# Self attention in 32-row and 32-column tiles, one batch per round, its jobs in one ring of three banks

## What was changed

Scores are matmuls of 32 rows by 32 rows, four tiles of the array at a time, from a single copy of the scaled queries. Values have the 32 value columns as weights and write the transposed output straight to 32 rows of PSUM each, so that the transposes of the output go; in their place the reciprocals of the row sums are spread over 512 columns and transposed. All 16 scores of a batch are written to four banks before the first maximum. All other jobs, the four transposes of numerators among them, take three banks in turn (`Ring`, already used by the first attention). The norms run one batch further ahead. The removed functions stand in the listing above.

```diff
-        Qb, KT1, V1, Pr1, PT1, xh1, xTq, xTy, On1, OT1, y0, xb1, xh3, xs1 = carve(
-            work[:, 0:8960], (P, 4, 4, S), (P, 4, S), (S, 512), (S, 2, 4 * S), (S, 2, 4 * S), (S, C), (P, CB, S),
-            (P, CB, S), (S, 512), (P, 4, S), (S, C), (S, C), (S, C), (S, C))
+        Q1, KT1, V1, Pr1, PT1, xh1, xTq, xTy, OT1, Rs1, y0, xb1, xh3, xs1 = carve(
+            work[:, 0:8960], (P, 4, S), (P, 4, S), (S, 512), (S, 4, 4, S), (S, 4, 4, S), (S, C), (P, CB, S), (P, CB, S),
+            (P, 4, S), (P, 512), (S, C), (S, C), (S, C), (S, C))
+        RT1 = Rs1[:, 0:4 * S].rearrange("p (c s) -> p c s", c=4)
...
+        u_xt, u_xtv, u_qp, u_q, u_kp, u_k, u_vp, u_v = c("xt"), c("xtv"), c("qp", 2), c("q", 2), c("kp"), c("k"), c("vp"), c("v")
+        u_s, u_mx, u_e, u_tr, u_pt, u_pv = c("s"), c("mx", 2), c("e", H), c("tr", 4), c("pt", 4), c("pv")
+        u_rcp, u_ro, u_rv, u_on, u_li, u_xo, u_ht, u_htv = (c(x) for x in ("rcp", "ro", "rv", "on", "li", "xo", "ht", "htv"))
+
+        def u_scores(b):
+
+            te.wait_ge(*u_q(b))
+            te.wait_ge(*u_k(b))
+            if u_e.due(b - 1):
+                te.wait_ge(*u_e(b - 1))
+            for c_ in range(4):
+                for r in range(4):
+                    ins = te.matmul(psS[0:S, r, c_ * S:(c_ + 1) * S], Q1[32 * r:32 * r + 32, c_, :],
+                                    KT1[32 * r:32 * r + 32, c_, :], start=True, stop=True)
             ins.then_inc(u_s.sem, 1)
 
-        def u_max(b, g):
-            ve.wait_ge(*u_s(b, g + 1))
-            ve.tensor_reduce(nmax[:, 4 * g:4 * g + 4], psS[0:S, g % 2, 0:4 * S].rearrange("p (h s) -> p h s", h=4),
+        def u_max(b, half):
+            ve.wait_ge(*u_s(b))
+            ve.tensor_reduce(nmax[:, 8 * half:8 * half + 8].rearrange("p (r c) -> p r c", r=2),
+                             psS[0:S, 2 * half:2 * half + 2, 0:4 * S].rearrange("p r (c s) -> p r c s", c=4),
                              AX.X, ALU.max, negate=True).then_inc(u_mx.sem, 1)
 
...
+        def u_exp(b, r):
+            ae.wait_ge(*u_mx(b, r // 2 + 1))
+            if u_tr.due(b - 1):
+                ae.wait_ge(*u_tr(b - 1))
+            for c_ in range(4):
+                ae.activation(Pr1[:, r, c_, :], psS[0:S, r, c_ * S:(c_ + 1) * S], ACT.Exp,
+                              bias=nmax[:, 4 * r + c_:4 * r + c_ + 1],
+                              accum_out=sums[:, bass.ds(b * H + 4 * c_ + r, 1)]).then_inc(u_e.sem, 1)
+
+        def u_transpose(b, r, bank):
+            te.wait_ge(*u_e(b, 4 * r + 4))
+            for c_ in range(4):
+                ins = te.transpose(bank[0:S, c_ * S:(c_ + 1) * S], Pr1[:, r, c_, :], ident[0:S, 0:S])
             ins.then_inc(u_tr.sem, 1)
 
...
+        def u_mask(b, r, bank):
+            ve.wait_ge(*u_tr(b, r + 1))
+            if u_pv.due(b - 1):
+                ve.wait_ge(*u_pv(b - 1))
+            ve.tensor_tensor(PT1[:, r, :, :], bank[0:S, 0:4 * S].rearrange("p (c s) -> p c s", c=4),
                              k["after"][0:S, :].unsqueeze(1).broadcast_to([S, 4, S]), ALU.mult).then_inc(u_pt.sem, 1)
 
...
+        def u_values(b):
+
+            te.wait_ge(*u_pt(b))
+            te.wait_ge(*u_v(b))
+            if u_on.due(b - 1):
+                te.wait_ge(*u_on(b - 1))
+            for c_ in range(4):
+                for r in range(4):
+                    at_ = P * c_ + 32 * r
+                    ins = te.matmul(psO[32 * r:32 * r + 32, c_ * S:(c_ + 1) * S], V1[:, at_:at_ + 32], PT1[:, r, c_, :],
+                                    start=True, stop=True)
             ins.then_inc(u_pv.sem, 1)
 
         def u_recip(b):
+
             ve.wait_ge(*u_e(b))
             if u_on.due(b - 1):
                 ve.wait_ge(*u_on(b - 1))
-            ve.reciprocal(rsum[:, :], sums[:, bass.ds(b * H, H)]).then_inc(u_rcp.sem, 1)
+            ve.reciprocal(Rs1[0:S, :].rearrange("p (h d) -> p h d", h=H),
+                          sums[:, bass.ds(b * H, H)].unsqueeze(2).broadcast_to([S, H, 32])).then_inc(u_rcp.sem, 1)
+
+        def u_rtr(b, bank):
+            te.wait_ge(*u_rcp(b))
+            transpose_blocks(Rs1[0:S, :], 4, S, bank).then_inc(u_ro.sem, 1)
+
+        def u_rcopy(b, bank):
+
+            ae.wait_ge(*u_ro(b))
+            ae.activation(RT1, psum_rows(4, S, bank), ACT.Copy).then_inc(u_rv.sem, 1)
 
         def u_divide(b):
-            ve.wait_ge(*u_rcp(b))
+            ve.wait_ge(*u_rv(b))
             ve.wait_ge(*u_pv(b))
-            if u_ot.due(b - 1):
-                ve.wait_ge(*u_ot(b - 1))
-            ve.tensor_tensor(On1.rearrange("p (h d) -> p h d", h=H), psO[0:S, :].rearrange("p (h d) -> p h d", h=H),
-                             rsum[:, :].unsqueeze(2).broadcast_to([S, H, 32]), ALU.mult).then_inc(u_on.sem, 1)
+            if u_li.due(b - 1):
+                ve.wait_ge(*u_li(b - 1))
+            ve.tensor_tensor(OT1, psO[:, 0:4 * S].rearrange("p (c s) -> p c s", c=4), RT1, ALU.mult).then_inc(u_on.sem, 1)
 
...
-        def u_qkproj(b, bank, g):
+        def project_rows(w, x, chunks, bank):
+            for i, g in enumerate(chunks):
+                for cb in range(CB):
+                    ins = te.matmul(bank[:, i * S:(i + 1) * S], w[:, cb, XH(g)], x[:, cb, :], start=cb == 0, stop=cb == CB - 1)
+            return ins
+
+        def u_qproj(b, half, bank):
             te.wait_ge(*u_xtv(b))
...
+            project_rows(wq1, xTq, (2 * half, 2 * half + 1), bank).then_inc(u_qp.sem, 1)
+
+        def u_kproj(b, bank):
+            te.wait_ge(*u_xtv(b))
+            project_rows(wk1, xTy, range(4), bank).then_inc(u_kp.sem, 1)
+
+        def u_qcopy(b, half, bank):
+            ve.wait_ge(*u_qp(b, half + 1))
+            if u_s.due(b - 1):
+                ve.wait_ge(*u_s(b - 1))
+            ve.tensor_scalar(Q1[:, 2 * half:2 * half + 2, :], psum_rows(2, S, bank), 32.0 ** -0.5,
+                             None, ALU.mult).then_inc(u_q.sem, 1)
+
+        def u_kcopy(b, bank):
+            ae.wait_ge(*u_kp(b))
+            if u_s.due(b - 1):
+                ae.wait_ge(*u_s(b - 1))
+            ae.activation(KT1, psum_rows(4, S, bank), ACT.Copy).then_inc(u_k.sem, 1)
...
+        ring1 = Ring(li=(-1, u_xo, 1), t0=(0, u_pt, 1), q0=(1, u_q, 1), t1=(0, u_pt, 2), q1=(1, u_q, 2), t2=(0, u_pt, 3),
+                     k=(1, u_k, 1), t3=(0, u_pt, 4), r=(0, u_rv, 1), h=(-1, u_htv, 1), v=(1, u_v, 1), x=(2, u_xtv, 1))
+        li1 = project_out(OT1, a1_li1, u_on, u_li)
         add_li1 = add_out(u_li, r1, u_xo)
...
         def a1_tensor(it):
+            if has(it - 1):
+                u_values(it - 1)
+            if has(it):
+                u_scores(it)
+            if has(it - 1):
+                li1(it - 1, ring1.place("li", it - 1))
+            if has(it):
+                u_transpose(it, 0, ring1.place("t0", it))
+            if has(it + 1):
+                u_qproj(it + 1, 0, ring1.place("q0", it + 1))
+            if has(it):
+                u_transpose(it, 1, ring1.place("t1", it))
+            if has(it + 1):
+                u_qproj(it + 1, 1, ring1.place("q1", it + 1))
+            if has(it):
+                u_transpose(it, 2, ring1.place("t2", it))
+            if has(it + 1):
+                u_kproj(it + 1, ring1.place("k", it + 1))
+            if has(it):
+                u_transpose(it, 3, ring1.place("t3", it))
+                u_rtr(it, ring1.place("r", it))
+            if has(it - 1):
+                transpose_h1(it - 1, ring1.place("h", it - 1))
+            if has(it + 1):
+                u_vproj(it + 1, ring1.place("v", it + 1))
+            if has(it + 2):
+                u_xtr(it + 2, ring1.place("x", it + 2))
...
         def a1_scalar(it):
+            if has(it):
+                u_vcopy(it, ring1.bank("v"))
+                for r in range(4):
+                    u_exp(it, r)
+            if has(it + 1):
+                u_kcopy(it + 1, ring1.bank("k"))
+            if has(it):
+                u_rcopy(it, ring1.bank("r"))
+            if has(it - 1):
+                copy_h1(it - 1, ring1.bank("h"))
+            if has(it + 2):
+                u_xcopy(it + 2, ring1.bank("x"))
...
         def a1_vector(it):
+            if has(it + 3):
+                combine(it + 3)
+            if has(it - 1):
+                u_divide(it - 1)
+            if has(it):
+                u_max(it, 0)
+            if has(it + 3):
+                ve.wait_ge(*c_cmb(it + 3))
+                nA.statistics(it + 3, X[:, it + 3, :])
+            if has(it - 1):
+                add_li1(it - 1, ring1.bank("li"))
+            if has(it + 3):
+                if nB.c_xh.due(it + 2):
+                    ve.wait_ge(*nB.c_xh(it + 2))
+                nA.apply(it + 3, X[:, it + 3, :], y0)
+            if has(it):
+                u_max(it, 1)
+            if has(it):
+                u_mask(it, 0, ring1.bank("t0"))
+            if has(it + 1):
+                u_qcopy(it + 1, 0, ring1.bank("q0"))
+            if has(it - 1):
+                ve.wait_ge(*u_xo(it - 1))
```

(137 more changed lines are left out.)

## The program it belongs to

```python
def _mha(x, y, ...):
    xn = _ln(x, lnx_g, lnx_b)
    yn = _ln(y, lny_g, lny_b)
    q = jnp.einsum('bsc,hcd->bhsd', xn, wq)
    k = jnp.einsum('btc,hcd->bhtd', yn, wk)
    v = jnp.einsum('btc,hcd->bhtd', yn, wv)
    a = jax.nn.softmax(jnp.einsum('bhsd,bhtd->bhst', q, k) * D ** (-0.5), axis=-1)
    if causal:
        mask = (jnp.arange(t)[None, :] > jnp.arange(s)[:, None])
        a = a * mask
    o = jnp.einsum('bhst,bhtd->bhsd', a, v)
    o = o.transpose(0, 2, 1, 3).reshape(x.shape[0], x.shape[1], H * D)
    x_out = x + o @ li1_w + li1_b
    h = jax.nn.gelu(_ln(x_out, ln3_g, ln3_b) @ li2_w + li2_b, approximate=False)
    return x_out + h @ li3_w + li3_b
```

## The kernel as it stood

| what | us |
|---|---|
| median of 3 executions (lowest, highest) | 1558.64 (1558.2, 1560.13) |
| the profiled execution | 1560.98 |
| its span | 1559.1 |
| TensorE busy (matmul), whole span | 1425.8 |
| VectorE, ScalarE, GpSimd busy, whole span | 917.4, 737.4, 384.3 |
| in the 20 us from 700 to 720: TensorE, VectorE, ScalarE, GpSimd busy | 18.53, 15.01, 11.55, 11.38 |
| in the 20 us from 720 to 740, likewise | 18.53, 14.75, 11.50, 11.12 |
| granted clock in both stretches, share of full speed | 1.00 |

### Its profile

How to read it: one execution, slowest core, us unless ns; L and a number is a source line. 1 busy time by engine, 2 the same in 40 slices (tenths; PEclk the granted TensorE clock), 3 DMA queues, 4 the chain that set the end, 5 groups by cost and what they waited for, 6 DMA issues and landing times.

```text
span 1559.1 us, 38397 instructions
## 1 busy us (share of the span) xinstructions
PE 1425.8 (91%) x11646; PEld 1092.1 (70%) x11647; DVE 917.4 (59%) x2510; ACT 737.4 (47%) x2393; POOL 384.3 (25%) x900
## 2 busy tenths in 40 slices
PE   6999999985999499999999998999999998998999
PEld 4767667764998387778875666777777776676666
DVE  5899999973222477777750027878788885123200
ACT  3666666642443255555442126666666665211121
POOL 0112222220000555555420012433334332101000
PEclk9999999986999699999999999999999999999899
DMA  3111111243221000000310000000000000000000
GB/s 99 45 50 46 46 49 49 64 138 124 72 68 61 28 17 12 12 15 15 116 39 5 0 5 12 12 6 10 6 8 10 5 5 1 0 1 1 9 15 24
DMA packets 42771, 50.62 MB, mean 32 GB/s; under 512 B 4704, under 2 KB 36176, under 8 KB 42576
## 3 DMA queue, kind: packets, MB, share of 16 engines
q1 hardware_dynamic: 39056, 41.89, 8.5%
q0 software_dynamic: 3072, 7.34, 1.6%
q10 hardware_dynamic: 576, 0.52, 0.1%
HBM read 37.69 MB, written 12.06 MB: 32 GB/s over the span
## 4 chain that ended last, share of the span: by engine, by line
issue 37%; PE 36%; POOL 15%; DVE 8%; DMA 1%; POOLq 1%; SPq 1%; DVEq 1%; ACT 0%; ACTq 0%
PE psum L1398 7%; PE psum L1377 7%; PE psum L937 4%; PE psum L915 4%; PE psum L373 3%; PE psum L342 2%; DVE nmax L349 2%; DVE work L388 2%; PE psum L420 2%; POOL junk L226 2%; POOL work L1021 2%; POOL arena L1061 1%; POOL arena L1053 1%; PE psum L432 1%; POOL arena L1056 1%
## 5 line engine op out<-in xcount | busy, mean ns | idle before, releaser
L358 ACT ACTIVATE wa<-psum,nmax 112x375 f32<-112x375 f32 x512 | 286.7, 573 | 196.3 <-DVE nmax L349 178.2
L349 DVE TENSOR_REDUCE nmax<-psum 112x2 f32<-112x750 f32 x256 | 227.4, 930 | 42.3 <-PE psum L342 40.5
L373 PE MATMUL psum<-const,wa 112*125 112x112 f32 x1536 | 246.1, 284 | 3.5 <-DVE work L490 0.5
L373 PEld LDWEIGHTS psum<-const,wa 112*125 112x125 f32 x1536 | 201.1, 190 | 34.7 <-issue 22.7
L388 DVE COPY work<-psum 125x448 f32<-125x448 f32 x256 | 156.9, 614 | 4.4 <-PE psum L373 4.3
L1104 ACT ACTIVATE work<-psum,nmax 112x112 f32<-112x112 f32 x256 | 87.9, 365 | 93.4 <-DVE nmax L1095 93.4
L342 PE MATMUL psum<-work 32*112 32x375 f32 x1024 | 119.9, 521 | 7.1 <-ACT wa L358 3.6
L401 PEld LDWEIGHTS psum<-work 125*32 125x32 f32 x3072 | 70.0, 109 | 70.5 <-issue 55.5
L226 POOL TENSOR_TENSOR junk<-const 1x1 f32<-1x1 f32 x240 | 45.0, 187 | 283.0 <-DMA slots_y<-work 152.5
L1398 PE MATMUL psum<-arena 128*112 128x256 f32 x512 | 113.2, 380 | 0.8 <-ACT arena L1387 0.6
L1398 PEld LDWEIGHTS psum<-arena 128*112 128x112 f32 x512 | 90.0, 177 | 22.9 <-issue 2.3
(11 more groups left out here) (231 smaller groups left out, 2664.6 us busy)
## 6 DMA issues: line engine op xcount, KB each, us to landing
work<-slots_x SPq DMA_DIRECT2D x35, 128.0 KB, 2.0
slots_y<-work SPq DMA_DIRECT2D x35, 128.0 KB, 1.7
arena<-in_w1e SPq DMA_DIRECT2D x16, 256.0 KB, 2.7
arena<-in_w2e SPq DMA_DIRECT2D x16, 256.0 KB, 3.2
work<-in_ctxT SPq DMA_DIRECT2D x16, 187.5 KB, 2.3
work<-in_ctx SPq DMA_DIRECT2D x16, 187.5 KB
wa<-in_a_li SPq DMA_DIRECT2D x2, 1024.0 KB, 9.4
arena<-in_a_li SPq DMA_DIRECT2D x2, 1024.0 KB, 8.8
```

The lines of the kernel that those rows point to most:

```text
L349: ve.tensor_reduce(nmax[:, 2 * p:2 * p + 2], psS[0:S, r:r + 2, 0:L], AX.X, ALU.max, negate=True).then_inc(self.mx.sem, 1)
L358: ae.activation(self.Pr[:, 2 * (p % 4) + i, :], psS[0:S, r, 0:L], ACT.Exp, bias=nmax[:, 2 * p + i:2 * p + i + 1], accum_out=sums[:, bass.d ...
L373: ins = te.transpose(bank[0:LK, i * S:(i + 1) * S], self.Pr[:, 4 * (g % 2) + r, kb * LK:(kb + 1) * LK], ident[0:S, 0:S])
```

## On the chip

The kernel now needs 0.75% more time.

| | median us | lowest to highest | ratio to before (95%) |
|---|---|---|---|
| kernel before | 1558.64 | 1558.2 to 1560.13 | |
| changed kernel | 1570.42 | 1570.03 to 1571.07 | 1.0075 (1.006 to 1.009) |

The change makes the kernel 11.8 us slower. The profiled execution's span is 1569.2 us against 1559.1 us.

A forecast was written before the change was run, and what follows sets the result against it. The prediction took TensorE, busy 18.53 of 20 us, to bound the stage before the change. From 1558.6 us it took 36 us for shorter rounds and added 4 us for the run-in: 1527 us, range 1503 to 1553 us.

The forecast's parts named there:

- a wider reciprocal: On VectorE in each batch: reciprocal over more columns, given no size of its own, inside a net saving of 1 us.
- a net saving of 1 us on VectorE: Per batch: four masked query copies go, two narrower ones and the reciprocal come; work falls from 12.8 to near 11.7 us.
- Tiles would save TensorE 4 us a batch in scores and values: Changed attention stage: values 1.0 us and scores 1.1 us a batch; TensorE's work falls from about 15.6 to 11.6 us.
- One batch, now a round from scores to scores, would take about 15 us: Changed stage: 17.4 us a batch becomes about 15 us, both engines waiting; 2.4 us times 15 gains 36 us.
- VectorE's work of 11.7 us a batch: Changed stage: VectorE's work falls from 12.8 to near 11.7 us a batch.
- A deeper run-in of 4 us: Start of the stage: a third batch combined before the first exponentials costs about 4 us.
- The way in which the kernel could be slower: TensorE idles some 3 us a round, clock 1.2 GHz through the stage, about 1600 us; chance of slower 0.11.

## Looking back

### Why the prediction was wrong

**The main cause: one VectorE instruction.** The change takes the reciprocals of the row sums over 112x512 elements, each sum repeated 32 times, where the kernel before took them over 112x16. That instruction takes 3.35 us, 3.1 us more than the narrow one. The prediction of 1527 us put "a wider reciprocal" into a net saving of 1 us on VectorE. Four masked query copies of 0.61 us less and two narrower ones of 0.4 us more save 1.6 us, so its sum leaves about 0.6 us for the reciprocal, near what a copy of that width takes (0.43 us). With the reciprocal over 16 columns and a copy to 512 in its place (0.25 + 0.43 us), and all else of the change kept, the kernel took 1517.1 us: 53 us less than with it, and 42 us under the kernel before. The price of the wide reciprocal is the step that failed, a term put at about 0.6 us that measured 3.1 us. All of the miss of 43 us hangs on it, and more: without it the kernel comes in 10 us under the forecast, though inside its range of 1503 to 1553 us. The trace of before held a warning: 0.24 us for 16 columns, a time too short to show a price per column, so that a price for 512 could not be taken from it nor from a copy.

**How 2.7 us more became 53 us.** In two steps.
- Length: at full clock a round takes 17.2 us with the wide reciprocal and 14.6 us with the narrow pair. That 2.6 us is nearly the whole difference of the instructions, 3.35 - 0.68 = 2.67 us. TensorE's next job transposes the reciprocals, so it waits for them, and it also wants the bank that the third mask frees, which VectorE takes behind the reciprocal. All that closes the round (value projection, values, division) stands behind this job. Whether another order would hide the reciprocal, with the masks ahead of it and its transposes later, was not tried. Over the stage this is 37 us: the kernel with TensorE kept busy in the wait took 1554.0 us, against 1517.1 us.
- Clock: while VectorE takes the reciprocals, TensorE stands idle 2.8 us in each round. After that wait the clock was granted at 1.2 GHz in six of ten steady rounds, where the value projection took about 3 us in place of 1.97 us and the round 18.4 to 19.1 us in place of 17.2 us. The wait was 2.82 us in all ten, and what decides which rounds are hit is open. With useless matmuls in that wait the clock stayed at 2.4 GHz and 16 us came back.

Together they outweigh what the tiles saved. 37 + 16 us is the 53 us above.

**Tiles would save TensorE 4 us a batch in scores and values: right.** Values start 0.90 us before the scores and the scores last 1.05 us, so both take 1.95 us of a round, where they took 6.1 us before. The estimates were 1.0 and 1.1 us. The total was put too low: TensorE's busy time went from about 16.0 to 12.8 us a batch, and not from 15.6 to 11.6 us (by the prediction's own row, 18.53 of 20 us over 17.4 us, the start is 16.1 us).

**One batch, now a round from scores to scores, would take about 15 us: right without the wide reciprocal.** It measured 14.6 us with the narrow one, and 18.2 us with the wide one over 574 to 756 us. VectorE's work of 11.7 us a batch would also have come: with the narrow pair it is busy for 12.0 us a round.

**A deeper run-in of 4 us: too small.** The first scores start 7.6 us later than before with the wide reciprocal, 4.8 us later with the narrow one. The reciprocal does not make that difference, since the first one of the stage runs only at 552.9 us, after these scores; its cause was not sought.

**The way in which the kernel could be slower named a mechanism that occurs, and made it too large.** The prediction had the clock fall for the whole stage because TensorE waits some 3 us in sum in each round. TensorE was idle for even more, 4.4 us of a round of 17.2 us, and the clock fell for a part of some rounds only, behind the wait of 2.8 us. With the short reciprocal, or with useless matmuls in the wait, 1.9 us of a round were idle, no wait was longer than 0.6 us, and from 560 to 740 us the clock did not fall at all. These runs shortened the longest wait and the sum of the waits together, so they do not tell which of the two counts. The fall of the clock cost 16 us and not the 41 us that the prediction's 1600 us implies.

**A second proof of the main cause.** Put alone into the kernel before, the wide reciprocal made it 78 us slower (1637.7 us), more than its own 50 us. By its profile about half of the growth is TensorE idle (37 us), with a wait of 2.4 us behind the reciprocal in each steady batch, and half is the same passes taking longer (40 us) at a granted clock of 0.83 to 0.96, as eight score passes in 1.70 us in place of 0.95 us.

### What to carry to other kernels

Broadcast the result of a costly elementwise operation, not its input: compute it once per distinct value and copy. When a change moves an operation that the trace shows only at a small size, its price at the new size is an open term; bound it by a range and not by what a copy costs. And one long instruction on a neighbour engine can cost more than its length where it opens a long wait in TensorE (here 16 us on top of 37): look at the granted clock in the stretches of 20 us, and at the same line's duration in successive rounds.

### What the runs showed of the hardware

- VectorE's reciprocal costs (3.353 - 0.253) / (512 - 16) = 6.25 ns a column, while a copy that writes as many columns takes 0.43 us in all, under 0.9 ns a column. The Trainium skill (page "VectorE: DVE Perf Modes", section "First, the fixed hardware budget") says that reciprocals run as an iterated divide with a repeat count of 8 in the pipe. The trace agrees in kind, a column costs several times a copy's.
- Value passes of 32 weight columns and score passes of 32 rows, four tiles at a time, take 0.03 us each from start to start in the changed kernel at 112 columns (32 value passes in 0.90 us), against 0.10 us for the full ones (0.12 us by busy time).
- Matmuls that compute nothing of use paid here: six passes of 512 columns (2.74 us) in each wait took 16 us off the kernel, by keeping the clock.
